# Expert slots of 256 rows, gate and up computed transposed, weights fetched per slot

## The diff under test

A slot has 256 rows, and there are 35. Gate and up are computed transposed: a 128x128 block of weights is the stationary side, the 256 rows move, so the hidden tile comes out with its features on the partitions and is the stationary side of the down product as it stands. The weight of an expert is applied to the down product's output, which is kept apart for the two experts. The split weights are no longer kept in SBUF for all four groups: each group's are stored in DRAM, and GpSimd fetches them for every slot into one of three buffers with an indirect DMA; where the buffer's last slot was of the same group, the index lies beyond the bound and nothing is moved. Normalising moves from GpSimd to VectorE; there are five row buffers instead of eight. The tables are made with slots of 256 rows, the second one earlier, counted in slots.

```diff
-    REGION = T + P
-    SLOTS = T // P + G - 1
-    ROWS = G * REGION + (G - 1) * P
+    PAIR = 2 * P
+    REGION = T + PAIR
+    SLOTS = T // PAIR + G - 1
+    ROWS = G * REGION + (G - 1) * PAIR
     R1 = 3
-    R2 = 8
+    R2 = 5
+    R3 = 3
...
+    FIRST = EARLY * S // PAIR - (G - 1)
     REST = SLOTS - FIRST
-    TAIL_SLOTS = 20
-    assert B == 16 and NT == 4 and R1 * 5 + 1 == B and SLOTS == 67 and FIRST == 37
+    TAIL_SLOTS = 14
+    assert B == 16 and NT == 4 and R1 * 5 + 1 == B and SLOTS == 35 and FIRST == 17
...
-        wguh = sb("wguh", [P, G, 2 * EF], F32R)
-        wgul = sb("wgul", [P, G, 2 * EF], F32R)
+        wst = [sb(f"wst{r}", [P, 2, 2 * EF], F32R) for r in range(R3)]
...
+            def store_experts(g):
+                sp.wait_ge(wl_done, g + 1)
+                sp.dma_start(wsplit[g * P:(g + 1) * P, :], wst[g % R3][:, :, :].rearrange("p v f -> p (v f)").bitcast(F32)).then_inc(
+                    w_stored[g % R3], 16)
...
             def load_rows(s):
                 if s.has(R2):
-                    sp.wait_ge(out_sent[s.buf], (s - R2).round * 16 + 16)
-                at = sp.value_load(slot_row[0:1, bass.ds(s.number, 1)], min_val=0, max_val=ROWS - P)
-                sp.dma_start(rowin[s.buf][:, :], scratch[bass.ds(at, P), :]).then_inc(rows_in[s.buf], 16)
-
-
-            sp.wait_ge(first_table, FIRST_TABLE)
+                    sp.wait_ge(out_sent[s.buf], (s - R2).round * 32 + 32)
+                at = sp.value_load(slot_row[0:1, bass.ds(s.number, 1)], min_val=0, max_val=ROWS - PAIR)
+                sp.dma_start(rowin[s.buf][:, :, :],
+                             scratch[bass.ds(at, PAIR), :].rearrange("(i p) r -> p i r", p=P)).then_inc(rows_in[s.buf], 16)
...
             def lower_weights(g):
                 pool.wait_ge(wh_done, g + 1)
-                nc.gpsimd.tensor_tensor(wgul[:, g, :], wgu[:, g, :], wguh[:, g, :].bitcast(F32),
+                nc.gpsimd.tensor_tensor(wst[g % R3][:, 1, :], wgu[:, g, :], wst[g % R3][:, 0, :].bitcast(F32),
                                         ALU.subtract).then_inc(wl_done, 1)
 
...
+            def fetch_weights(s):
+                if s.off < R3:
+                    pool.wait_ge(w_stored[s.off], 16 * ((G - 1 - s.off) // R3 + 1))
+                else:
+                    pool.wait_ge(u_ready, (s - R3).count(2, 2))
+                pool.wait_ge(indexed, 1 if s.off < FIRST else 2)
+                nc.gpsimd.indirect_dma_start(
+                    out=wst[s.off % R3][:, :, :].rearrange("p v f -> p (v f)").bitcast(F32), out_offset=None, in_=wsplit,
+                    in_offset=bass.IndirectOffsetOnAxis(ap=wrow[:, s.off:s.off + 1], axis=0),
+                    bounds_check=G * P - 1, oob_is_err=False).then_inc(w_fetched[s.off % R3], 16)
...
+                pool.wait_ge(out_done, s.count(2, 2))
+                for i in range(2):
+                    nc.gpsimd.indirect_dma_start(
+                        out=out_d.rearrange("b s d -> (b s) d"),
+                        out_offset=bass.IndirectOffsetOnAxis(ap=rowin[s.buf][:, i, TOKEN:TOKEN + 1].bitcast(I32), axis=0),
+                        in_=outb[s.buf][:, i, :], in_offset=None, bounds_check=T - 1, oob_is_err=False
+                    ).then_inc(out_sent[s.buf], 16)
...
+            for r in range(R3):
+                pool.wait_ge(w_stored[r], 16 * ((G - 1 - r) // R3 + 1))
+            for s in range(R3):
+                fetch_weights(Turn(R2, 0, s))
+            scatter(n12)
...
+            for s in range(SLOTS):
+                if s + R3 < SLOTS:
+                    fetch_weights(Turn(R2, 0, s + R3))
...
+            def round_rows(n):
+                act.wait_ge(yT_ready, n.count(1, 1))
+                if n.has(2):
+                    act.wait_ge(u_ready, (n - 2).count(2, 2))
+                nc.scalar.activation(yh[n.off % 2][:, :], ps_y[:, 0:PAIR], ACT.Copy).then_inc(yh_done, 1)
+
+            def activate(s, h):
+                act.wait_ge(g_ready, s.count(2, h + 1))
+                if s.has(1):
+                    act.wait_ge(h_done, (s - 1).count(2, h + 1))
+                nc.scalar.activation(act_g[h][:, :], ps_g[h][:, :], ACT.Silu).then_inc(silu_done, 1)
...
-                if slot_live(s, 1):
-                    n = s - 1
-                    act.wait_ge(hT_ready, n.count(1, 1))
-                    if n.has(2):
-                        act.wait_ge(y_ready, (n - 2).count(1, 1))
-                    nc.scalar.activation(hidT[n.buf % 2][:, :], ps_ht[:, :], ACT.Copy).then_inc(hT_done, 1)
...
-                nc.vector.tensor_copy(wguh[:, g, :], wgu[:, g, :]).then_inc(wh_done, 1)
+                if g >= R3:
+                    dve.wait_ge(w_stored[g % R3], 16)
+                nc.vector.tensor_copy(wst[g % R3][:, 0, :], wgu[:, g, :]).then_inc(wh_done, 1)
...
+                    nc.vector.tensor_tensor(same_grp[:, R3:FIRST], grp_all[:, R3:FIRST], grp_all[:, 0:FIRST - R3],
+                                            ALU.is_equal).then_inc(first_table, 1)
+                    first_after(16)
+                    nc.vector.scalar_tensor_tensor(out=wanted[0:1, 0:FIRST], in0=same_grp[:, 0:FIRST], scalar=float(2 * G),
+                                                   in1=grp_all[:, 0:FIRST], op0=ALU.mult, op1=ALU.add).then_inc(first_table, 1)
...
+            def index_weights(a, b):
+                nc.vector.scalar_tensor_tensor(out=wrow[:, a:b], in0=ps_index[:, a:b], scalar=float(P),
+                                               in1=lane[:, 0:1].to_broadcast([P, b - a]), op0=ALU.mult,
+                                               op1=ALU.add).then_inc(indexed, 1)
...
+            def normalise(n):
+                dve.wait_ge(rows_in[n.buf], n.round * 16 + 16)
+                if n.has(2):
+                    dve.wait_ge(yT_ready, (n - 2).count(1, 1))
+                rt = rowin[n.buf]
+                for i in range(2):
+                    nc.vector.tensor_scalar(yn[n.off % 2][:, i, :], rt[:, i, 0:D], rt[:, i, NEGMEAN:NEGMEAN + 1],
+                                            rt[:, i, RSTD:RSTD + 1], ALU.add, ALU.mult).then_inc(yn_done, 1)
+
+            def lower_rows(n):
+                dve.wait_ge(yh_done, n.count(1, 1))
+                nc.vector.tensor_tensor(yl[n.off % 2][:, :], ps_y[:, 0:PAIR], yh[n.off % 2][:, :].bitcast(F32),
+                                        ALU.subtract).then_inc(yl_done, 1)
+
+            def hide(s, h):
+                dve.wait_ge(silu_done, s.count(2, h + 1))
+                dve.wait_ge(u_ready, s.count(2, h + 1))
+                if s.has(2):
+                    dve.wait_ge(y_ready, (s - 2).count(2, 2))
+                nc.vector.tensor_tensor(hid[s.off % 2][h][:, :], act_g[h][:, :], ps_u[h][:, :], ALU.mult).then_inc(h_done, 1)
+
+            def finish(n):
+                for i in range(2):
+                    dve.wait_ge(y_ready, n.count(2, i + 1))
+                    nc.vector.scalar_tensor_tensor(out=outx[:, i, :], in0=ps_out[i][:, 0:D],
+                                                   scalar=rowin[n.buf][:, i, WGT:WGT + 1], in1=rowin[n.buf][:, i, 0:D],
+                                                   op0=ALU.mult, op1=ALU.add).then_inc(out_part, 1)
+                if n.has(R2):
+                    dve.wait_ge(out_sent[n.buf], (n - R2).round * 32 + 32)
+                for i in range(2):
+                    dve.wait_ge(out_part, n.count(2, i + 1))
+                    nc.vector.scalar_tensor_tensor(out=outb[n.buf][:, i, :], in0=ps_out[i][:, D:2 * D],
+                                                   scalar=rowin[n.buf][:, i, WGT + 1:WGT + 2], in1=outx[:, i, :],
+                                                   op0=ALU.mult, op1=ALU.add).then_inc(out_done, 1)
+
...
             def step2(s):
+                if slot_live(s, 0):
+                    hide(s, 0)
                 if slot_live(s, -1):
+                    lower_rows(s + 1)
+                if slot_live(s, -2):
+                    normalise(s + 2)
+                if slot_live(s, 1):
+                    finish(s - 1)
                 if slot_live(s, 0):
+                    hide(s, 1)
 
...
-            def split_matmul(out, hi, lo, whi, wlo, start, stop):
-
-                nc.tensor.matmul(out, hi, whi, start=start, stop=False)
-                nc.tensor.matmul(out, hi, wlo, start=False, stop=False)
-                return nc.tensor.matmul(out, lo, whi, start=False, stop=stop)
-
...
+            def product(s, h, v, out, done):
+                w, hi, lo = wst[s.off % R3], yh[s.off % 2], yl[s.off % 2]
+                for c in range(2):
+                    at = v * EF + (2 * h + c) * P
+                    o = out[:, c * PAIR:(c + 1) * PAIR]
+                    nc.tensor.matmul(o, w[:, 0, at:at + P], hi[:, :], start=True, stop=False)
+                    nc.tensor.matmul(o, w[:, 1, at:at + P], hi[:, :], start=False, stop=False)
+                    last = nc.tensor.matmul(o, w[:, 0, at:at + P], lo[:, :], start=False, stop=True)
```

(220 more changed lines are left out.)

108 lines of the change are left out of this document (42 added, 66 removed).

## The program it belongs to

```python
w = (macro_full[:, :, None] * micro_full).reshape(T, NUM_EXPERTS)   # one group of 4 per row, both experts of it
gate = silu(einsum('td,edf->tef', xf, gate_w))   # D 128, F 256
up = einsum('td,edf->tef', xf, up_w)
h = gate * up
out = einsum('te,tef,efd->td', w, h, down_w)
return x + out
```

## Baseline

| | before |
|---|---|
| time, median of 3 | 381.29 us (381.27 to 381.62) |
| profiled execution, its time / its span | 383.12 us / 381.3 us |
| TensorE busy, share of the span | 356.8 us, 94% |
| TensorE weight loads | 290.0 us, 76% |
| VectorE | 255.2 us, 67% |
| GpSimd | 241.8 us, 63% |
| ScalarE | 224.7 us, 59% |
| granted TensorE clock, mean | 0.992 |
| DMA moved | 26.13 MB |

### Its profile

How to read it: one execution, slowest core, us unless ns; L and a number is a source line. 1 busy time by engine, 2 the same in 40 slices (tenths; PEclk the granted TensorE clock), 3 DMA queues, 4 the chain that set the end, 5 groups by cost and what they waited for, 6 DMA issues and landing times. The chain is left out here.

```text
span 381.3 us, 9142 instructions
## 1 busy us (share of the span) xinstructions
PE 356.8 (94%) x2315; PEld 290.0 (76%) x2315; DVE 255.2 (67%) x1266; ACT 224.7 (59%) x577; POOL 241.8 (63%) x299
## 2 busy tenths in 40 slices
PE   4889999999999999988999999999989999999980
PEld 3557677777777777766898888888878888888870
DVE  3668999899999988987655674544534454454530
ACT  3687788888888887655547444454444544445430
POOL 4486578888888887778357676555454554545541
PEclk9999999999999999999999999999999999999996
DMA  8743222222222110022012222111211111121100
GB/s 213 225 148 99 78 79 85 86 86 79 87 84 87 58 58 24 31 76 66 24 46 63 66 58 59 59 43 46 72 52 51 43 55 46 38 59 39 38 27 7
DMA packets 36896, 26.13 MB, mean 69 GB/s; under 512 B 4711, under 2 KB 34792, under 8 KB 36848
## 3 DMA queue, kind: packets, MB, share of 16 engines
q1 hardware_dynamic: 31840, 16.69, 15.6%
q0 software_dynamic: 4192, 8.66, 6.5%
q10 hardware_dynamic: 816, 0.20, 0.4%
HBM read 16.40 MB, written 9.33 MB: 68 GB/s over the span
## 5 line engine op out<-in xcount | busy, mean ns | idle before, releaser
L500 POOL DMA_INDIRECT out_dram<-outb,rowin x67 | 67.9, 1014 | 77.2 <-DVE outb L1174 70.4
L1165 DVE SCALAR_TENSOR_TENSOR hid<-act_g,rowin,bank 128x256 f32<-128x256 f32 x134 | 58.4, 477 | 78.9 <-PE bank L1373 67.0
L434 POOL DMA_INDIRECT sorted_rows<-row,place x64 | 62.9, 983 | 18.5 <-issue 18.5
L1423 PEld LDWEIGHTS bank<-wd,hidT 128*128 128x128 f32 x536 | 69.9, 191 | 6.2 <-issue 0.8
L1423 PE MATMUL bank<-wd,hidT 128*128 x536 | 70.6, 274 | 0.6 <-DVE outb L1174 0.6
L1371 PE MATMUL bank<-wguh,yh 128*128 x134 | 64.3, 480 | 0.1
L640 ACT ACTIVATE yh<-bank 128x128 fp32r<-128x128 f32 x67 | 18.6, 277 | 67.4 <-PE bank L1379 67.4
L645 ACT ACTIVATE act_g<-bank 128x512 f32<-128x512 f32 x67 | 40.0, 597 | 29.0 <-PE bank L1373 29.0
L1373 PE MATMUL bank<-wguh,yl 128*128 x134 | 52.7, 393 | 0.0
L1372 PE MATMUL bank<-wgul,yh 128*128 x134 | 52.6, 393 | 0.0
L1239 PE MATMUL bank<-probsT,xn 128*128 128x512 f32 (+3 forms) x128 | 46.1, 442 | 0.5 <-ACT probsT L561 0.4
(11 more groups left out here) (156 smaller groups left out, 701.5 us busy)
## 6 DMA issues: line engine op xcount, KB each, us to landing
rowin<-sorted_rows SPq DMA_DIRECT2D x67, 68.0 KB, 1.8
xin<-in_L_attn_x_dram SPq DMA_DIRECT2D x16, 256.0 KB, 2.7
xres<-in_L_attn_x_dram SPq DMA_DIRECT2D x16, 256.0 KB, 2.7
out_dram<-outb,rowin POOLq DMA_INDIRECT x67, 2.3
wgu<-in_L_ffn_gate_w_dram SPq DMA_DIRECT2D x4, 256.0 KB, 3.7
wgu<-in_L_ffn_up_w_dram SPq DMA_DIRECT2D x4, 256.0 KB, 4.0
wd<-in_L_ffn_down_w_dram SPq DMA_DIRECT2D x4, 256.0 KB, 4.7
sorted_rows<-row,place POOLq DMA_INDIRECT x64
```

The source lines that it names most:

```text
L434: nc.gpsimd.indirect_dma_start(out=scratch, out_offset=bass.IndirectOffsetOnAxis(ap=place[n.buf][:, i:i + 1], axis=0), in_=row[n.buf][:, i ...
L500: nc.gpsimd.indirect_dma_start(out=out_d.rearrange("b s d -> (b s) d"), out_offset=bass.IndirectOffsetOnAxis(ap=rowin[s.buf][:, TOKEN:TOKE ...
L1165: nc.vector.scalar_tensor_tensor(out=hid[s.buf % 2][:, e * F:(e + 1) * F], in0=act_g[s.buf % 2][:, e * F:(e + 1) * F], scalar=rowin[s.buf] ...
L1423: last = nc.tensor.matmul(ps_out[:, 0:D], hidT[n.buf % 2][:, c * P:(c + 1) * P], wd[:, bass.ds(gd, 1), c, :].rearrange("p g d -> p (g d)") ...
```

## On the chip

Slower: a run takes 4.8% more time than it did.

| | before | after |
|---|---|---|
| time, median | 381.46 us (381.27 to 381.69, 4 runs) | 400.53 us (398.41 to 403.63, 4 runs) |
| ratio, 95% interval | | 1.0481 [1.0424, 1.0537] |
| profiled execution, time / span | 383.12 / 381.3 us | 403.63 / 401.8 us |
| DMA moved | 26.13 MB | 56.18 MB |

The kernel became 4.8% slower, where 366 us, 4% faster, was forecast. First the page's span and busy times.

A forecast was written before the change was run, and what follows sets the result against it. TensorE was taken to bound the expert stage: 35 slots of 4.85 us, 170 us against 190, save 20 us; 3 us for delayed rows and 2 for first fetch and drain come back: 381.3 - 20 + 5 gives 366 us, between 352 and 387.

The forecast's parts named there:

- TensorE sets the pace, and a slot of 256 rows is cheaper than two of 128.: Expert stage: TensorE bounds it; a 256-row slot takes 4.85 us against 5.68 for two old ones, 20 us less overall.
- 0.18 was taken: TensorE's slot estimate: 0.18 us for two row transposes, beside 2.9 for 24 products and 1.78 for the down product.
- VectorE has some 3.6 us per slot and is below TensorE.: Expert stage: VectorE's products, normalising and output additions take some 3.6 us per slot, still below TensorE's 4.85.
- A change of group brings fetches that nearly fill the DMA engines, and row traffic queues behind them.: Group changes: three 1 MB fetches in a row, 3.7 us each; with row traffic DMA is busy 4.7 of 4.85 us.
- I allow 3 us: Expert stage: 3 us in all for row loads and output stores queueing behind fetches, with little slack in five row buffers.
- a fetch has two slots to land: Weight fetches, up to 24 moved: most of their time hides, since each has two slots to land.
- The rival that was named: Row ring: nearly all 24 fetches delay it about 1.2 us, 29 us return instead of 5, near 390 us; slower 0.17.
- 2 us for the first fetch and a longer drain: Start and end of the expert stage: 2 us added for the first fetch and a longer drain.

## Looking back

### Why the prediction was wrong

The main cause: the buffers for a slot's rows are in a loop that had almost no slack, and the weight fetches made it longer than the slots that it has. VectorE normalises the rows of a slot, then finishes an older one; only the store of that one frees its buffer, the next rows are loaded into it, and VectorE normalises them. With five buffers these rows belong to the slot two further on, so the loop has the time of two slots, 2 x 5.03 = 10.06 us. In the chain that was followed, at 232 to 243 us, it took 11.2 us with fetches in flight: 1.65 of normalising and finishing, 1.3 between the issues of a slot's two stores, 2.25 for the second store to land, 4.5 for the load and 1.5 of gaps and issue. VectorE waited 42.7 us for row loads, and TensorE behind it. Eight buffers instead of five brought 400.5 us down to 382.7 (ratio to the kernel before 0.9988 instead of 1.0481); leaving out the fetches after the first three, with five buffers, gave 383.4 us (0.9993); both, 381.4 us (0.9946). The cost of about 18 us needs both partners.

The change was to gain 15 us and the profiled run lost 20.5, which makes 35.5 us: 22.7 are waits in the stage (what its slots took beyond their pace without waits, lower clock included), 9.2 its start and drain, 3.6 the slots themselves (the last slot is counted in the drain). The first of these is the loop for the most part; without it the change would have come out even, not faster.

Point by point:

- *TensorE sets the pace, and a slot of 256 rows is cheaper than two of 128.* The second half is right. The estimate was 4.85 us against 5.68; a slot without waits took 5.03. The 24 products are 0.12 us apart, as estimated, and the down product took the 1.8 us that it was given. Most of the error is in the switches: 0.31 us from the row transposes to the down product where 0.18 was taken. Over 35 slots the 0.18 us per slot are 6 us. But TensorE did not set the pace: with its waits a slot took 5.88 us on average.
- *VectorE has some 3.6 us per slot and is below TensorE.* The sum holds roughly: with eight buffers VectorE is busy for 26.3 of 40 us (305 to 345 us), 3.3 us per slot. But its busy time did not bound it: its waits lay in the order of its program, with the finishing of one slot behind the normalising of another.
- *A change of group brings fetches that nearly fill the DMA engines, and row traffic queues behind them.* That the fetches delay the rows was right and was named: the moved bytes rose by 30 MB, and row loads took a median of 3.7 us to land, where loads of half the size took 1.8. The size explains little of this: with the later fetches left out, a load of the new size landed in 2.28 us. The Trainium skill says in "DMA: Bandwidth & Descriptors", section "Queues, rings and completion order", that a DMA engine goes round between the queues with work, a packet at a time. That landings stretch while fetches run agrees with it; no run here shows the packets' order.
- *"I allow 3 us" for delays of rows.* This is the step that failed. The stage's waits rose by 25.7 us in the profiled run, and 20.3 us went again with eight buffers (of 28.9 us of waits 8.6 were left). The prediction held that a fetch has two slots to land, and no wait for weights stands among the long ones; it did not add up the loop that the row loads are in. Put a load of 2.28 us into the chain in place of the 4.5 and the loop is 9.0 us (an estimate): 1 us of slack in 10.06, less than the fetches added to a load. The rival that was named was this: some 1.2 us for each of 24 fetches, 29 us in all, and an end near 390 us. No row gave its 1.2 us, so that it came near (25.7 us over 24 fetches, 1.1 us each) is partly luck. Its end was too low mostly by what the start and the drain took.
- *2 us for the first fetch and a longer drain.* Too little as well: it was 11.2 us. The start came 2.4 us later, and from the last row transposes to the end it took 28.0 us instead of 19.2. Of these 8.8 us, 4.2 lie before the end of the last down product (13.4 us instead of 9.2, in slots of 5.03 us instead of 2.84), 1.8 in the finishing and the two stores behind it, and 2.8 behind the issue of the last store (10.6 us instead of 7.9), where no engine has a record; what they are is open. In the kernel with eight buffers the sum closes: start +3.0, slots -16.4, waits +5.4, drain +8.1, together 0.1 us. So what the cheaper slots saved went to the ends of the pipeline and to the waits that were left.

### What to carry to other kernels

When a slot doubles and the buffers shrink, add up the whole loop that frees a buffer (finish, store, load, first use, in the order of the engine that does two of these) and compare it with the number of slots it has, by landing times under the new traffic. A transfer that hides by itself may still stretch a loop that had no slack. Added buffers are then worth as much as removing the traffic: here three more gave 382.7 us, the missing fetches 383.4, and one more buffer already 386.1. Count fill and drain in slots too: here the drain grew from 19.2 to 28.0 us although the steady pace fell.

### What the runs showed of the hardware

The moving side of 256 columns cost no more per column than one of 512: with a weight load for each, products started 0.12 us apart, against 0.26 us for 512 columns before (0.78 us for three, with the change-over).

After some waits TensorE went on at the lower of its two clock levels, 1.2 GHz instead of 2.4. TensorE's timeline of the changed kernel:

```profile
276.31 3.67 PE L1479 MATMUL bank<-wd,hid 128*128 x16 [1.92 <-DVE hid L1177]
...
294.12 0.44 PE L1448 MATMUL bank<-ident,yn 128*128 128x128 f32 x2 [0.72 <-DVE yn L1164]
296.58 3.49 PE L1479 MATMUL bank<-wd,hid 128*128 x16 [2.02 <-DVE hid L1177]
...
331.84 2.05 PE L1479 MATMUL bank<-wd,hid 128*128 x16 [1.68 <-DVE hid L1177]
```

After 2.02 us without work the 16 down passes took 3.49 us instead of 2.05, at a granted clock of 0.55 (296.58 to 300 us); after 1.92 us they took 3.67, at 0.52. After a wait of 1.68 us they took 2.05 again, at 1.00. So a wait can cost more than its own length, here 1.4 and 1.6 us more.
